# Turning the stacks of context keys and of half the query heads by DMA in a decoder block with two attentions and a mixture of experts

## The chip, the cores and the metric

The kernel runs on one core of one Trainium2 chip. The metric is the device time of one execution in microseconds (us). Before the change the median of three runs was 359.88 us (359.69 to 360.05).

## The reference

One decoder block works on x of shape 4 batches x 256 tokens x 256 channels, in float32:

```python
x = x + attn(layernorm(x), w_attn, w_proj, norm_w)            # causal, 16 query heads of 16, 4 key heads, rope
x = x + xattn(layernorm(x), ctx, q_w, k_img_w, v_img_w, o_w)  # 16 heads of 16 over 256 context tokens
x = x + ffn(layernorm(x))                                     # 8 experts of 176, top 2, and a shared one of 352
```

Self-attention: `qkv = x @ w_attn`; rope on q and k; softmax of q·k/4 under the causal mask; the product with v; the projection `w_proj`; an RMS norm with a weight. Cross-attention: q and k are linear maps with bias and an RMS norm over all 256 channels, each with a weight; softmax of q·k/4 over all 256 context tokens; times v; the output map with bias. (The context has 256 tokens and all of them fall to the image part; the text part is empty.) The feed-forward part has a router softmax, its top two experts by their weights, `silu(gate) * up` for every expert, and the sum of the down products with the shared expert's.

## The kernel before, in words

All five engines run one list of steps each. The lists are written out as text in `PLAN` (lines 40 and on), one for the tensor, vector, scalar, gpsimd and sync engine; a token such as `x_m3.1` is step `x_m`, number 3, of batch 1. Each engine takes its list strictly in order; a step waits on semaphores for what it reads. `BANKS` gives for every result of TensorE which of seven PSUM banks it takes, in TensorE's order; the eighth bank sums the down products. So the order is fixed ahead: an engine that waits doesn't do later work meanwhile.

A batch passes through three stages. Four batches are interleaved: while batch b is in cross-attention, batch b+1 is in self-attention, and the feed-forward steps of the batch before are laid between the attention steps.

**Float32 dot products from bf16.** A head has 16 channels. To get float32-like products from bf16 matmuls, every value is cut in three bf16 parts (high, middle, low), and six copies of the 16 channels stand side by side: 96 columns, `SW = 6 * HD`. The positions differ between queries and keys so that one matmul over 96 rows sums the six products that matter. The stack is built on token rows: ScalarE writes the high part three times (`high`, line 543), POOL or VectorE subtracts it (`rest`, line 440), ScalarE writes the middle part twice (`middle`, line 551), and POOL or VectorE writes the low part (`low`, line 448). `stack` holds 128 tokens x 2 tiles x 16 heads x 96 columns; it is used in turn by the self queries (`q`), the context keys (`ck`) and the cross queries (`xq`). `stack_k` holds the four self key heads.

**Turning the stacks.** For the scores the 96 columns must lie on partitions. Steps `self_T`, `ctx_T` and `x_T` do this on TensorE (`unstack`, line 1033): each of the four groups of a batch transposes 4 heads x 2 token tiles, eight transposes into one PSUM bank. Then the step of the same name on VectorE (groups 0 and 2) or ScalarE (groups 1 and 3) copies 96 x 1024 bf16 out of the bank (`move`, line 432) into `QT` (queries) or `KT_x` (context keys). That is twelve group steps per batch, and one more, `self_Tk`, for the self keys. In all there are 48 groups on the shared stack.

**Maxima and scores.** Steps `self_m`, `x_m` (lines 1050 to 1052 and 1062) form the scores of one head with queries on partitions, and VectorE takes the row maximum (lines 816 and 818). POOL cuts the maxima of eight heads into three bf16 parts (`parted`, lines 687 to 693), TensorE turns them (`self_nm`, `x_nm`, line 1074), VectorE copies them to `mT` (line 829), and a DMA of the sync engine puts them as rows 96 to 98 into `QT` (line 473). The keys' rows 96 to 127 hold -1, the queries' rows 99 to 127 hold 0, so that the second product over all 128 rows (steps `self_s`, `x_s`, lines 1091 to 1098) gives score minus maximum with keys on partitions. ScalarE takes the exponential (line 571) into one of `PSLOTS = 6` slots of `prob`. Steps `self_v`, `x_v` (line 1120) multiply four heads with their values; a slot is free again when the group of four that used it is done. Steps `self_o`, `x_o` (line 1132), a projection, and the norms close the stage.

`QT` is shared by all eight attention cores (self or cross of a batch), so it's rewritten only after the scores that read it.

**Feed-forward.** `F` steps (line 978) are 12 matmuls of 128 x 256 each, `D` steps (line 1197) are six; 14 of each per batch.

**Sync engine.** Its list has the loads of x and of the 20 pieces of weights (`W`, through two staging places), the identity, the 16 placements of maxima and the stores.

## Time and profile before

| what | before |
|---|---|
| median of 3 runs | 359.88 us |
| the profiled execution | 359.89 us, its span 358.1 us |
| TensorE busy | 324.7 us, 91% of the span |
| VectorE busy | 254.4 us, 71% |
| ScalarE busy | 207.7 us, 58% |
| GpSimd busy | 191.1 us, 53% |
| mean granted TensorE clock | 0.988 of full speed |
| TensorE's share of the chain that ended last | 79% |

The profiler records one execution; its span runs from the first to the last instruction, and 1.8 us of the execution's time lie around it. In the rows PE is TensorE's matmuls, PEld its weight loads, DVE is VectorE, ACT ScalarE, POOL GpSimd, and SPq the sync engine's issue of DMAs. A matmul's recorded duration holds its latency, so matmuls that follow each other closely overlap in the record; the distance between their starts is what each costs TensorE. The chain is followed back from the last instruction to whatever released each step.

### The profile page before, as it was taken

To read this page: it belongs to the slowest core of one execution; us is meant where nothing else is said; L and a number is where in the kernel's file an instruction comes from. 1 tells how busy PE (TensorE), PEld (TensorE's weight loads), DVE (VectorE), ACT (ScalarE), POOL (GpSimd) and SP (SyncE) were. 2 spreads that over 40 slices of the span, in tenths; PEclk is the share of its full clock that TensorE was granted. 3 is DMA by queue.
4 is the path that set the end of the run, shared out by engine and by line. 5 is a ranking of instruction groups with operands and counts; after the bars stand their busy time and mean duration, and the time that the engine had idled before them with its cause. 6 is when DMAs were issued, how large, how long until landed. Compare 5 with 4: busy or idle time off the path is not lost.

```text
span 358.1 us, 8397 instructions
## 1 busy us (share of the span) xinstructions
PE 324.7 (91%) x3108; PEld 276.4 (77%) x3108; DVE 254.4 (71%) x659; ACT 207.7 (58%) x449; POOL 191.1 (53%) x326
## 2 busy tenths in 40 slices
PE   1489797749999999999999999999999999999994
PEld 0477486636679888678978998889887889898993
DVE  3569479887969979987965698788953665266432
ACT  3443976575987684877478438758166424344441
POOL 6756789875766713407353443625245326455753
PEclk9999989998999999999999999999999999999998
DMA  8324140432210000000000000000000000000000
GB/s 264 117 58 132 49 136 5 110 91 73 89 31 3 12 21 2 4 4 3 1 3 2 3 2 31 3 0 2 1 5 2 3 29 2 2 0 33 0 2 29
DMA packets 9052, 12.18 MB, mean 34 GB/s; under 512 B 1468, under 2 KB 7324, under 8 KB 9012
## 3 DMA queue, kind: packets, MB, share of 16 engines
q1 hardware_dynamic: 7392, 9.48, 8.8%
q10 hardware_dynamic: 1620, 2.17, 2.0%
q8 instruction: 25, 0.41, 0.5%
q14 instruction: 15, 0.12, 0.1%
HBM read 10.40 MB, written 1.05 MB: 32 GB/s over the span
## 4 chain that ended last, share of the span: by engine, by line
PE 79%; DVE 8%; POOL 4%; ACT 4%; issue 3%; DMA 1%; POOLq 0%; DVEq 0%; ACTq 0%
PE bank L978 33%; PE bank L1197 10%; PE bank L1033 7%; PE bank L1120 6%; PE bank L1062 3%; PE bank L1001 3%; PE bank L1132 2%; PE bank L1097 2%; PE bank L1050 2%; PE bank L1184 2%; PE bank L1091 2%; ACT prob L571 2%; PE bank L1098 2%; PE bank L1052 2%; DVE xn L741 1%
## 5 line engine op out<-in xcount | busy, mean ns | idle before, releaser
L571 ACT ACTIVATE prob<-bank 128x384 f32<-128x384 f32 (+1 forms) x128 | 62.2, 556 | 23.9 <-PE bank L1094 12.4
L672 POOL TENSOR_TENSOR act_l<-stage,act_h 128x256 fp32r<-128x256 f32 (+1 forms) x56 | 41.5, 744 | 38.8 <-ACT act_h L604 38.5
L943 DVE SCALAR_TENSOR_TENSOR stage<-stage,bank 128x256 f32<-128x256 f32 (+1 forms) x56 | 23.2, 417 | 39.2 <-ACT stage L590 38.8
L678 POOL TENSOR_TENSOR stage<-stage 128x256 f32<-128x256 f32 x44 | 32.5, 741 | 30.3 <-DVE stage L948 24.4
L604 ACT CAST act_h<-stage 128x256 fp32r<-128x256 f32 (+1 forms) x56 | 22.6, 408 | 33.2 <-PE bank L1197 22.7
L818 DVE TENSOR_REDUCE mx<-bank 128x2 f32<-128x512 f32 x64 | 39.8, 677 | 2.9 <-PE bank L1062 2.8
L590 ACT ACTIVATE stage<-bank 128x256 f32<-128x256 f32 (+1 forms) x56 | 21.6, 388 | 25.5 <-PE bank L978 14.9
L1197 PE MATMUL bank<-wd_h,act_h 128*128 128x256 f32 (+1 forms) x112 | 34.0, 304 | 1.7 <-POOL act_l L672 1.7
L816 DVE TENSOR_REDUCE mx<-bank 128x3 f32<-128x384 f32 x64 | 32.4, 548 | 3.6 <-PE bank L1052 3.5
L978 PE MATMUL bank<-fT_h,wg_h 128*128 128x256 f32 (+1 forms) x112 | 34.1, 305 | 0.5 <-DVE fT_l L749 0.5
L1033 PE MATMUL bank<-identb,stack 128*96 128x128 bf16 x384 | 29.5, 231 | 4.8 <-DVE stack L448 3.4
L1033 PEld LDWEIGHTS bank<-identb,stack 128*96 128x96 bf16 x384 | 26.5, 132 | 7.4 <-DVE stack L448 3.6
L1197 PE MATMUL bank<-wd_l,act_h 128*128 128x256 f32 (+1 forms) x112 | 31.6, 282 | 0.0
L1197 PE MATMUL bank<-wd_h,act_l 128*128 128x256 f32 (+1 forms) x112 | 31.5, 281 | 0.0
L978 PE MATMUL bank<-fT_l,wg_h 128*128 128x256 f32 (+1 forms) x112 | 31.4, 280 | 0.0
L978 PE MATMUL bank<-fT_h,wg_l 128*128 128x256 f32 (+1 forms) x112 | 31.3, 280 | 0.0
L978 PE MATMUL bank<-fT_h,wu_l 128*128 128x256 f32 (+1 forms) x112 | 31.3, 279 | 0.0
L978 PE MATMUL bank<-fT_h,wu_h 128*128 128x256 f32 (+1 forms) x112 | 31.2, 279 | 0.0
L978 PE MATMUL bank<-fT_l,wu_h 128*128 128x256 f32 (+1 forms) x112 | 31.2, 278 | 0.0
L978 PEld LDWEIGHTS bank<-fT_h,wg_h 128*128 128x128 f32 (+1 forms) x112 | 20.9, 187 | 5.3 <-issue 4.3
L1197 PEld LDWEIGHTS bank<-wd_h,act_h 128*128 128x128 f32 (+1 forms) x112 | 21.2, 189 | 3.8 <-issue 2.0
L948 DVE SCALAR_TENSOR_TENSOR stage<-stage,bank 128x256 f32<-128x256 f32 (+1 forms) x56 | 23.1, 416 | 1.2
(185 smaller groups left out, 1012.2 us busy)
## 6 DMA issues: line engine op xcount, KB each, us to landing
stage<-in_wg SPq DMA_DIRECT2D x4, 442.0 KB, 3.3
stage<-in_wu SPq DMA_DIRECT2D x4, 440.0 KB, 3.3
stage<-in_wd SPq DMA_DIRECT2D x4, 384.0 KB, 3.2
x_res<-in_x SPq DMA_DIRECT2D x4, 256.0 KB, 4.7
rot<-in_ctxT ACTq DMA_DIRECT2D x4, 256.0 KB, 2.7
out<-x_res SPq DMA_DIRECT2D x4, 256.0 KB, 2.2
rows<-in_rows ACTq DMA_DIRECT2D x1, 896.0 KB, 7.0
stage<-in_w_attn SPq DMA_DIRECT2D x1, 384.0 KB, 3.5
```

What stands on the lines that cost most here:

```text
L571: A.activation(prob[:, prob_turn[kind + "_s", b, h], 0:width], banks[kind + "_s", b, h][:, 0:width], ACT.Exp, scale=HD ** -0.5)\
L590: A.activation(act[0:r, n % 2], banks["F", b, n][0:r, 0:S], ACT.Tanh, scale=0.5).then_inc(tanh_ready.sem, 1)
L604: A.copy(act_p[0][0:r, m % 2], act[0:r, m % 2]).then_inc(ah_ready.sem, 1)
L672: L.tensor_tensor(act_p[1][0:r, m % 2], act[0:r, m % 2], act_p[0][0:r, m % 2], ALU.subtract).then_inc(al_ready.sem, 1)
L678: L.tensor_tensor(act[:, n % 2], act[:, n % 2], cb[:, c // 2 % 2, c % 2 * S:(c % 2 + 1) * S], ALU.mult).then_inc(fc_ready.sem, 1)
L816: ins = V.tensor_reduce(mx[:, :, h], ps[:, 0:3 * P].rearrange("p (b k) -> p b k", k=P), AX.X, ALU.max)
L818: ins = V.tensor_reduce(mx[:, 0:TT, h], two(ps[:]), AX.X, ALU.max)
L943: V.scalar_tensor_tensor(part, part, 1.0, g, ALU.add, ALU.mult).then_inc(fa_ready.sem, 1)
L948: V.scalar_tensor_tensor(part, part, 0.5, u, ALU.mult, ALU.mult).then_inc(fb_ready.sem, 1)
L978: ins = e.matmul(out, lhs[i][:, c, lcols], rhs[j][:, c, rcols], start=n == 0, stop=n == len(todo) - 1, skip_group_check=True)
L1033: ins = e.transpose(heads_of(st, b, g)[:, h, tile(t)], stk[:, t, 4 * g + h, :], identb[:])
L1197: ins = e.matmul(two(Y[:])[:, t], act_p[ai][0:r, m % 2, tile(t)], wd[wi][0:r, c, :], start=m == 0 and t == 0 and i == 0, stop=m == NCH - 1 ...
```

## The change

Who turns which group:

| step | batch 0 | batches 1, 2, 3 |
|---|---|---|
| `self_T` groups 0, 1 | TensorE | TensorE |
| `self_T` groups 2, 3 | TensorE | DMA (`self_D1`, `self_D3`) |
| `ctx_T` groups 0 to 3 | DMA (`ctx_D0` to `ctx_D3`) | the same |
| `x_T` groups 0, 1 | TensorE | TensorE |
| `x_T` groups 2, 3 | DMA (`x_D1`, `x_D3`) | the same |

- A new step on the sync engine issues `dma_start_transpose` from `stack` to `QT` or `KT_x`. Number n is token tile n // 2 and half n % 2 of the heads. One DMA turns one tile of eight heads: 128 partitions x 1024 bf16, which is eight blocks of 128 x 128 and 256 KB. There are 6 for the self queries, 16 for the context keys and 8 for the cross queries: 30.
- It waits for the low part of its tile, and with tile 0 for the last score of the core before that reads the place it writes to.
- The stack gets 128 columns per head instead of 96. The 32 spare columns are set to -1 once, by a VectorE memset of the whole stack ahead of its list (128 x 2048 as f32); the memset of `KT_x`'s rows (32 x 2048) goes, and so does POOL's of `QT`'s rows 96 to 127. The rows 96 to 98 of the queries still get the maxima by the same DMA. The scores are now products over 99 rows (`SK = SW + 3`), not 128.
- `prob` has five slots instead of six, which pays for the wider stack.
- Rewriting the stack waits for the DMAs that read it (`unstacked`), and the maxima of groups 2 and 3 wait for the DMA's semaphore (`group_ready`).
- 30 group steps of TensorE (240 transposes) and their 30 copies (15 on VectorE, 15 on ScalarE) are gone. All five lists and `BANKS` are written anew. In the new TensorE list all scores of self-attention of batch b+1 stand ahead of `x_T0` of batch b, where before some stood among the `x_m` steps.

```diff
@@ -28,7 +28,8 @@
 LN_EPS, RMS_EPS = 1e-5, 1e-6
 MASKED = -3.0e38
 SW = 6 * HD
-PSLOTS = 6
+SK = SW + 3
+PSLOTS = 5
 VW = 32
 VC = HD + 1
 Q_BIAS, K_BIAS, V_BIAS, O_BIAS, Q_NORM, K_NORM, A_NORM = range(7)
...
-        self_s2.1 self_s3.1 xq.0 self_v0.1 self_m13.1 self_m14.1 self_s4.1 self_s5.1 self_s6.1 self_s7.1 self_m15.1 self_v1.1 self_nm1.1 x_T0.0 x_T1.0
-        self_s8.1 self_s9.1 x_m0.0 x_m1.0 x_m2.0 x_m3.0 x_m4.0 x_m5.0 x_m6.0 x_m7.0 self_s10.1 self_s11.1 x_T2.0 self_s12.1 self_v2.1 x_m8.0 x_m9.0
-        x_m10.0 x_m11.0 self_s13.1 self_s14.1 self_s15.1 x_T3.0 self_Tk.2 x_nm0.0 self_v3.1 x_m12.0 x_m13.0 x_m14.0 x_m15.0 self_o0.1 self_o1.1 x_s0.0
+        self_s5.1 self_s6.1 self_v0.1 self_nm1.1 ln1_T.0 self_s7.1 self_v1.1 xq.0 self_s8.1 self_s9.1 self_s10.1 self_s11.1 self_s12.1 self_s13.1
+        self_s14.1 self_s15.1 self_v2.1 x_T0.0 x_T1.0 x_m0.0 x_m1.0 x_m2.0 x_m3.0 x_m4.0 x_m5.0 x_m6.0 x_m7.0 self_v3.1 x_m8.0 x_m9.0 x_m10.0
+        self_o0.1 self_o1.1 x_m11.0 x_m12.0 self_y.1 x_m13.0 x_nm0.0 self_Tk.2 x_m14.0 self_proj.1 x_m15.0 x_s0.0 x_s1.0 x_s2.0 x_s3.0 self_T0.2
...
     "sync": """
-        x_load.0 W0.0 ident.0 x_load.1 W1.0 x_load.2 x_load.3 W2.0 W3.0 W4.0 W5.0 self_nm0.0 W6.0 W7.0 self_nm1.0 W8.0 W9.0 W10.0 W11.0 self_nm0.1
-        W12.0 W13.0 self_nm1.1 W14.0 W15.0 W16.0 x_nm0.0 W17.0 x_nm1.0 W18.0 W19.0 self_nm0.2 self_nm1.2 x_nm0.1 x_nm1.1 self_nm0.3 self_nm1.3 x_nm0.2
-        store.0 x_nm1.2 x_nm0.3 x_nm1.3 store.1 store.2 store.3""",
+        x_load.0 W0.0 ident.0 x_load.1 x_load.2 W1.0 x_load.3 W2.0 W3.0 W4.0 W5.0 W6.0 self_nm0.0 self_nm1.0 W7.0 W8.0 self_D1.1 self_D3.1 W9.0 W10.0
+        ctx_D0.0 ctx_D1.0 ctx_D2.0 self_nm0.1 ctx_D3.0 W11.0 W12.0 self_nm1.1 W13.0 W14.0 x_D1.0 x_D3.0 W15.0 W16.0 x_nm0.0 W17.0 W18.0 x_nm1.0 W19.0
+        self_D1.2 self_D3.2 self_nm0.2 ctx_D0.1 ctx_D1.1 ctx_D2.1 ctx_D3.1 self_nm1.2 x_D1.1 x_D3.1 x_nm0.1 x_nm1.1 self_D1.3 self_D3.3 self_nm0.3
+        ctx_D0.2 ctx_D1.2 ctx_D2.2 ctx_D3.2 self_nm1.3 x_D1.2 x_D3.2 x_nm0.2 store.0 x_nm1.2 ctx_D0.3 ctx_D1.3 ctx_D2.3 ctx_D3.3 x_D1.3 x_D3.3 x_nm0.3
+        store.1 x_nm1.3 store.2 store.3""",
 }
...
-        if self.before[key] is not None:
-            e.wait_ge(*self.before[key])
+        before = self.before[key]
+        for signal in before if isinstance(before, list) else [before]:
+            if signal is not None:
+                e.wait_ge(*signal)
...
+class Moves:
+
+
+    def __init__(self, step, sems):
+        self.done = {}
+        for engine, sem in sems.items():
+            n = 0
+            for name, number, b in tokens(engine):
+                if name == step:
+                    n += 1
+                    self.done[b, number] = sem, n
+
+    def __call__(self, b, g):
+        return self.done[b, g]
+
+
+class Turned:
+
+
+    def __init__(self, step, half, sem):
+        self.sem, self.batches, self.before = sem, [b for name, number, b in tokens("sync") if name == step and number == half], {}
+
+    def __contains__(self, b):
+        return b in self.batches
+
+    def __call__(self, b):
+        return self.sem, 32 * (self.batches.index(b) + 1)
+
+    def wait_free(self, e, b):
+        if self.before[b] is not None:
+            e.wait_ge(*self.before[b])
 
...
-        stack = sb("stack", [P, TT, NH, SW], BF16)
+
+        stack_all = sb("stack", [P, TT, NH * P], BF16)
+        stack = stack_all[:].rearrange("p t (h c) -> p t h c", c=P)[:, :, :, 0:SW]
         stack_k = sb("stack_k", [P, TT, NKV, SW], BF16)
 
         QT = sb("QT", [P, NH, S], BF16)
...
-        QTs_ready, QTx_ready, KTx_ready = ((sig(n + "_even_ready", 2), sig(n + "_odd_ready", 2)) for n in ("QTs", "QTx", "KTx"))
+        moved = {st: Moves(st, {"vector": sem(st + "_by_vector"), "scalar": sem(st + "_by_scalar")}) for st in ("self_T", "ctx_T", "x_T")}
+        turned = {st: [Turned(st[:-1] + "D", half, sem(f"{st}_turned{half}")) for half in range(2)] for st in moved}
+        stack_const = sem("stack_const")
...
-        stack_turn = Shared("scalar", {n: lambda b, s=s: banks.ready(s, b, 3) for n, s in
+        def unstacked(st):
+
+            return lambda b: [turned[st][half](b) if b in turned[st][half] else banks.ready(st, b, 2 * half + 1) for half in range(2)]
+
+        def group_ready(st, b, g):
+            return turned[st][g // 2](b) if b in turned[st][g // 2] else moved[st](b, g)
+
+
+        cores = [(name[:-2], b) for name, number, b in tokens("tensor") if name in ("self_s", "x_s") and number == 0]
+        cross = [c for c in cores if c[0] == "x"]
+
+        for st in turned:
+            for half in range(2):
+                for b in turned[st][half].batches:
+                    turns, this = (cross, ("x", b)) if st == "ctx_T" else (cores, (st[:-2], b))
+                    i = turns.index(this)
+                    turned[st][half].before[b] = banks.ready(turns[i - 1][0] + "_s", turns[i - 1][1], (half + 1) * NH // 2 - 1) if i else None
+
+        stack_turn = Shared("scalar", {n: unstacked(s) for n, s in
                                        (("q_hi", "self_T"), ("ck_hi", "ctx_T"), ("xq_hi", "x_T"))})
...
         def move(st, copy, e):
-            dst, signals = GROUPED[st]
+            dst, _ = GROUPED[st]
 
             def step(b, g):
                 e.wait_ge(*banks.ready(st, b, g))
-                copy(dst[0:SW, 4 * g:4 * g + 4], heads_of(st, b, g)).then_inc(signals[g % 2].sem, 1)
+                copy(dst[0:SW, 4 * g:4 * g + 4], heads_of(st, b, g)).then_inc(moved[st](b, g)[0], 1)
             return step
...
+            def turn(st):
+                dst, which = GROUPED[st]
+
+                def step(b, n):
+                    t, half = divmod(n, 2)
+                    h0 = half * NH // 2
+                    if t == 0:
+                        turned[st][half].wait_free(sp, b)
+                    sp.wait_ge(*low_ready[which](b, t + 1))
+                    sp.dma_start_transpose(dst[:, h0:h0 + NH // 2, t * P:(t + 1) * P], stack_all[:, t, h0 * P:(h0 + NH // 2) * P])\
+                        .then_inc(turned[st][half].sem, 16)
+                return step
+
+            program("sync", {"self_D": turn("self_T"), "ctx_D": turn("ctx_T"), "x_D": turn("x_T"), "W": weight, "self_nm": place_maxima("self"), "x_nm": place_maxima("x"), "store": store, "x_load": load_x,
                              "ident": load_identity})
...
                     if t == 0 and which != "k":
+                        e.wait_ge(stack_const, 1)
                         stack_turn.wait_free(e, which + "_hi", b)
...
             e.wait_ge(pool_const, 2)
-            L.memset(KT_s[SW:P].bitcast(F32), minus_one_twice).then_inc(pool_const, 1)
+            L.memset(KT_s[SW:SK].bitcast(F32), minus_one_twice).then_inc(pool_const, 1)
             e.wait_ge(pool_const, 3)
-            L.memset(QT[SW:P].bitcast(F32), 0.0).then_inc(pool_const, 1)
-            e.wait_ge(pool_const, 4)
...
-                V.memset(KT_x[SW:P].bitcast(F32), minus_one_twice).then_inc(cross_const, 1)
                 e.wait_ge(rows_loaded, 16)
                 V.tensor_tensor(rows[:, K_NORM], rows[:, K_NORM], rows[:, Q_NORM], ALU.mult).then_inc(cross_const, 1)
 
+            V.memset(stack_all[:].bitcast(F32), minus_one_twice).then_inc(stack_const, 1)
...
-                    e.wait_ge(*QTs_ready[g % 2](b, g // 2 + 1))
+                    e.wait_ge(*group_ready("self_T", b, g))
-                    e.wait_ge(*QTx_ready[g % 2](b, g // 2 + 1))
-                    e.wait_ge(*KTx_ready[g % 2](b, g // 2 + 1))
+                    e.wait_ge(*group_ready("x_T", b, g))
+                    e.wait_ge(*group_ready("ctx_T", b, g))
...
-                        kT = KT_s[:, h // GQ]
+                        kT, qT = KT_s[0:SK, h // GQ], QT[0:SK, h]
-                        e.matmul(ps[:, 0:S], kT[:, 0:P], QT[:, h, :], start=False, stop=False, skip_group_check=True)
-                        ins = e.matmul(ps[:, S:S + P], kT[:, P:S], QT[:, h, P:S], start=False, stop=True, skip_group_check=True)
+                        e.matmul(ps[:, 0:S], kT[:, 0:P], qT, start=False, stop=False, skip_group_check=True)
+                        ins = e.matmul(ps[:, S:S + P], kT[:, P:S], qT[:, P:S], start=False, stop=True, skip_group_check=True)
                     else:
-                        kT = KT_x[:, h]
-                        e.matmul(ps[:, 0:S], kT[:, 0:P], QT[:, h, :], start=True, stop=True, skip_group_check=True)
-                        ins = e.matmul(ps[:, S:2 * S], kT[:, P:S], QT[:, h, :], start=True, stop=True, skip_group_check=True)
+                        kT, qT = KT_x[0:SK, h], QT[0:SK, h]
+                        e.matmul(ps[:, 0:S], kT[:, 0:P], qT, start=True, stop=True, skip_group_check=True)
+                        ins = e.matmul(ps[:, S:2 * S], kT[:, P:S], qT, start=True, stop=True, skip_group_check=True)
```

## Rows read from the trace of the kernel before

**Rows 1.** The page: the span, and TensorE's busy time.
```profile
span 358.1 us, 8397 instructions
PE 324.7 (91%) x3108; PEld 276.4 (77%) x3108; DVE 254.4 (71%) x659; ACT 207.7 (58%) x449; POOL 191.1 (53%) x326
```

**Rows 2.** Busy time of each engine in three stretches; columns in line one.
```profile
core 0: us, PE busy (x) PEld busy (x) DVE busy (x) ACT busy (x) POOL busy (x), PEclk, DMA share, GB/s
40.00:80.00 40.00, 28.84 (x304) 23.24 (x301) 30.10 (x70) 28.74 (x59) 32.79 (x50) 0.95 0.29 84
80.00:340.00 260.00, 257.31 (x2500) 220.79 (x2501) 192.43 (x509) 155.68 (x344) 123.62 (x213) 0.99 0.04 13
340.00:358.10 18.10, 13.12 (x102) 11.76 (x100) 5.44 (x13) 5.47 (x14) 8.71 (x12) 0.95 0.04 15
```

**Rows 3.** The same view for line 1033 alone: TensorE, then its weight loads.
```profile
0.00:80.00 80.00, 9.88 (x114) 9.28 (x115) 0.98 0.35 106
80.00:260.00 180.00, 21.95 (x304) 19.67 (x304) 0.99 0.05 15
```

**Rows 4.** The chain that ended last: shares by engine and line.
```profile
PE 79%; DVE 8%; POOL 4%; ACT 4%; issue 3%; DMA 1%; POOLq 0%; DVEq 0%; ACTq 0%
PE bank L978 33%; PE bank L1197 10%; PE bank L1033 7%; PE bank L1120 6%; PE bank L1062 3%; PE bank L1001 3%; PE bank L1132 2%; PE bank L1097 2%; PE bank L1050 2%; PE bank L1184 2%; PE bank L1091 2%; ACT prob L571 2%; PE bank L1098 2%; PE bank L1052 2%; DVE xn L741 1%
```

**Rows 5.** Pieces of that chain in time: start us, us, what.
```profile
47.73 2.48 PE bank L1033 x32
...
74.55 0.83 ACT wu_h L496
...
79.85 1.94 PE bank L1033 x16
...
247.79 1.79 PE bank L1033 x32
```

**Rows 6.** Line 432, the copies: durations ns min/median/max; who waited, us and times.
```profile
L432 DVE COPY QT<-bank x16: 675/686/689, 20.6 to 250.1; 96x1024 bf16<-96x1024 bf16 x16
L432 ACT COPY QT<-bank x16: 999/1008/1044, 21.4 to 249.6; 96x1024 bf16<-96x1024 bf16 x16
...
  PEld bank L1062: 0.9, 3
```

**Rows 7.** The page's groups: row maxima (818, 816), exponentials (571).
```profile
L571 ACT ACTIVATE prob<-bank 128x384 f32<-128x384 f32 (+1 forms) x128 | 62.2, 556 | 23.9 <-PE bank L1094 12.4
...
L818 DVE TENSOR_REDUCE mx<-bank 128x2 f32<-128x512 f32 x64 | 39.8, 677 | 2.9 <-PE bank L1062 2.8
...
L816 DVE TENSOR_REDUCE mx<-bank 128x3 f32<-128x384 f32 x64 | 32.4, 548 | 3.6 <-PE bank L1052 3.5
```

**Rows 8.** ScalarE waiting for a slot of prob: total us, times, longest.
```profile
ACT prob L571 <- PE bank L1120: 2.5, 5, 0.9
```

**Rows 9.** Timeline of ScalarE, then TensorE, in batch 0's first heads.
```profile
35.10 2.62 ACT L571 ACTIVATE prob<-bank 128x384 f32<-128x384 f32 x6 [0.43 <-PE bank L1094]
...
37.23 0.85 PE L1120 MATMUL bank<-prob,V_s 128*17 128x256 f32 x16
```

**Rows 10.** The page's DMA rows: queue packets, MB, share; an issue's KB and us.
```profile
q1 hardware_dynamic: 7392, 9.48, 8.8%
...
out<-x_res SPq DMA_DIRECT2D x4, 256.0 KB, 2.2
```

**Rows 11.** Line 473, the placing of maxima, and the first product that reads one.
```profile
L473 SPq DMA_DIRECT2D QT<-mT x16: 698/716/901, 31.0 to 264.1; - x16
...
34.62 0.28 PE L1091 MATMUL bank<-mask_k,identb 128*128 128x256 bf16 x1
```

**Rows 12.** VectorE: first reductions of the first cross-attention.
```profile
83.39 3.08 DVE L818 TENSOR_REDUCE mx<-bank 128x2 f32<-128x512 f32 x5 [1.73 <-PE bank L1062]
```

**Rows 13.** The key memset, and VectorE's first instruction with the idle time before.
```profile
L956 DVE MEMSET KT_x<- x1: 1765/1765/1765, 15.0 to 15.0; 32x2048 f32 x1
...
3.59 0.75 DVE L728 BATCH_NORM_STATS2 bn<-x_res 128x6 f32<-128x256 f32 x2 [3.59 <-DMA x_res<-in_x]
```

203 lines of the change are left out of this document (99 added, 104 removed).

## The prediction

> **What bounds the kernel now.** I read the page's head first: TensorE is busy 91% of the span, the next engine 71% [rows 1]. A share over the whole span hides its stages, so I read the busy time by stretches next [rows 2]. From 80 to 340 us TensorE is busy 257.3 of 260.0 us, VectorE 192.4, ScalarE 155.7. Between 40 and 80 us it's different: TensorE is idle for 11.2 of 40 us, and its clock is 0.95 of full. The edges, before 40 us and after 340 us, belong to the loads, the first batch and the last down products, which the change hardly touches. The chain of waits agrees: 79% of it is TensorE's, and line 1033, the turning of the stacks, is 7% of the span [rows 4]. So a matmul taken away after 80 us should shorten the kernel by what it costs TensorE in issue, and one taken away before 80 us only where it stands on the chain.
>
> The profiled execution took 359.89 us for its span of 358.1; the median is 359.88. I work from 359.9 and leave the 1.8 us around the span as they are.
>
> **The transposes removed.** Thirty groups of eight go: 6 of the self queries, 16 of the context keys, 8 of the cross queries, 240 transposes. How much one costs has two readings. In a close run 32 take 1.79 us, 56 ns each [rows 5]. By stretches, line 1033's busy time from 80 to 260 us is 21.95 us for 304, 72 ns each [rows 3]; that has the latency at the end of each run in it, which mostly, not always, lies beside the next step. Before 80 us, 114 transposes are recorded. All 40 of batch 0's self-attention stay there; of batch 1's 40, 16 go, and 32 of the context go. So 48 are removed before 80 us and 192 after it. After 80 us that is 192 x 56 ns = 10.8 us to 192 x 72 ns = 13.9 us. I take the middle, 12.3 us.
>
> Before 80 us the average is 9.88 / 114 = 87 ns, so 48 are worth 4.2 us at most, and nothing if all of them lie in TensorE's idle time. Of the run of 32 at 47.7 us, which is on the chain with 2.48 us, the half goes [rows 5]. The other groups there stand beside waits of other engines: the chain then passes a weight cast on ScalarE at 74.55 us. I take 2.0 us. What is late next in this stretch is that chain through casts and stack building, which the change leaves as it is. A shorter gap would also give back some of the slow clock: the run of 16 at 79.85 us, right after the longest gap, took 1.94 us, where the run of 32 took 1.79. I count nothing for that.
>
> **The copies removed.** Thirty copies of 96 x 1024 go: 15 on VectorE at 0.69 us, 10 us in all, and 15 on ScalarE at 1.01 us, 15 us in all [rows 6]. Neither engine is the bound after 80 us; beside TensorE's work they are hidden. Where maxima of the cross-attention wait for the copy, the first matmul waited 0.9 us in three places [rows 6], and the reductions of VectorE follow each other without a gap there [rows 12]. So the gain lies between 0 and about 3 us (the 0.9 us, and 0.69 us in each of three cross-attentions that VectorE paces). I take 1.0 us.
>
> **The DMAs added.** The trace has no transposing DMA. The nearest row by size is a store of 256 KB, which lands 2.2 us after its issue [rows 10]; by kind, the placing of maxima from SBUF to SBUF: its first issue at 31.0 us was read by the product at 34.62 us, so it landed in at most 3.6 us [rows 11]. What counts for the path is the pair `D1`, `D3` of the queries, because TensorE may start head 8's maximum only when both have landed, while heads 0 to 7 still come through TensorE. The cover of the cross pair: from the first transposes of `x_T0` at 79.85 us to the first reduction at 83.39 us is 3.5 us [rows 5, 12], and eight reductions of 0.677 us are 5.4 [rows 7]: 8.9 us. Of the self pair: eight reductions of 0.548 us are 4.4 [rows 7], 16 transposes at 56 ns are 0.9 [rows 5] and ScalarE's copy is 1.0 [rows 6]: 6.3 us. The context's four DMAs have far longer in the list.
>
> What does a pair take? Below: two times 256 KB at the queue's rate. The queue's packets took 8.8% of 16 engines' span, 504 us of one engine for 9.48 MB, so all 16 move 301 KB per us: 1.7 us, and 2.2 us to land: 3.9 us. Above: one token's 128 columns of a head are 256 bytes, a pair has 2048 such pieces, and at the queue's 68 ns per packet on 16 engines that is 8.7 us, with the landing 10.9 us. At the lower end nothing waits. At the upper the self pair is 4.6 us late three times and the cross pair 2.0 us late four times, 22 us. I take about 5.5 us for a pair, near the row of the same size, and 0.5 us for a pair that is late now and then. (The Trainium skill, "Advanced Engine Details and Errata", section "X-Bar Transpose (TRN2)", says that transposing DMAs are as fast as ordinary ones on this chip. By that the pair would be at my lower end and this term nothing; no row here shows it.)
>
> On the sync engine, 30 issues are added. Ones that wait hold what is listed behind them: the self pair waits for the last score of the core before, and weights and placements of maxima are behind it. Weights are only needed by the feed-forward steps later, and each placement belongs to heads that come after the pair's own wait, so I take nothing, up to a landing's 2.2 us for each of the 14 placements from batch 1 on in the bad case of slow DMAs (below).
>
> **What the pair's wait forces.** `x_D1` writes over the self queries of heads 8 to 15, so all 16 self scores of the next batch now stand ahead of `x_T0`. Before, some exponentials lay beside the cross reductions. From batch 1 on there are feed-forward steps to fill with; for batch 0's cross-attention there are none. Eight exponentials of 0.556 us [rows 7] are 4.4 us: the cost is between 0 and 4.4, and I take 1.0 us, since TensorE has the scores, values and output steps to do meanwhile.
>
> **Five slots.** With six places, the exponentials of heads 4 and 5 go ahead while heads 0 to 3 are multiplied with values; now only head 4's does. In batch 0, six exponentials ran in one piece from 35.10 to 37.72 us while the first group's product stood at 37.23 to 38.08 us [rows 9]. With five slots the sixth would have waited till 38.1, some 0.9 us. ScalarE's waits for a slot total 2.5 us now [rows 8]. There are 24 groups with a following group in their core; at one exponential each the upper bound is 24 x 0.556 = 13.3 us, the lower is 0 wherever ScalarE has other work or isn't awaited. As it is busy only 60% after 80 us [rows 2], I take 1.5 us.
>
> **At nothing.** The memset of the whole stack is 2048 f32 per partition, as the one of `KT_x` that took 1.77 us [rows 13]; VectorE is idle for its first 3.59 us, so it's hidden, and uncovered it would cost 1.8 us. Its predecessor at 15.0 us goes, which was off the chain. Products over 99 rows instead of 128 stream the same columns: nothing. The new orders and banks: nothing on average, and by what a bad or good place is worth, 3 us either way.
>
> **Sum.** 359.9 - 12.3 - 2.0 - 1.0 + 0.5 + 1.0 + 1.5 = 347.6 us. With the smaller and larger ends of the likely terms this case has a range of 340 to 353 us.
>
> **Rivals.**
>
> *The gap closes too (B).* The new order may fill the 11.2 us of idle TensorE between 40 and 80 us; ctx turning no longer needs banks and copies in it. For it: 10 + 15 us of copies less on the two engines that feed this stretch. Against: the chain there is casts and stack building. If about 8 us of it go beside the removed work, 339 us.
>
> *The slots and the order eat it (C).* Slots at half their bound (6.7 us) and the lost overlap at 2.5 us, in place of 1.5 and 1.0: 347.6 + 6.7 = 354 us, spread from 350 to 361. For it: batches 0 and 1 have little filler. Against: few slot waits now.
>
> *The DMA turns block by block (D), the slower side.* If one DMA is not spread but handled as eight blocks, each at the 0.716 us that the sync engine's queue takes for a placement [rows 11], it takes 5.7 us, a pair 11.5, and with the rest of a landing (3.6 - 0.7) 14.4 us. The cross pair is then 5.5 us late four times and the self pair 8.1 us three times, 46 us; TensorE works strictly in order, so filler behind the wait doesn't help, only what stands between. With two thirds of it on the path, the time is 347.6 + 31 = 379 us. It decides from a pair time of about 7 us on; gain and loss balance near 10 us (12.3 us of lateness in seven places is 1.8 each, on a mean cover of 7.8). For it: no row shows such a DMA. Against: the rows of plain ones are at 2 to 4 us. (The Trainium skill, "VectorE: DVE Perf Modes", section "The three transpose paths", gives 1309 ns for one 128 x 128 bf16 block by DMA against 390 ns on TensorE. If eight blocks follow one another at that, an instruction is 10.5 us, a pair 21 us, and the kernel would be over 400 us. TensorE's own figure is far from the trace's 56 ns in a close run, so such figures may be of single ones, and I keep the chance of this case low.)
>
> **How the numbers follow.** A (347.6): 0.58. B (339): 0.12. C (354): 0.15, of it 0.11 faster, 0.03 within 0.2% and 0.01 slower. D (379): 0.15, of it 0.01 within. About 0.2% is what a measurement of this kernel can tell from no change. Faster: 0.58 + 0.12 + 0.11 = 0.81; same 0.04; slower 0.15. The range for 8 in 10 goes from 336 us (into B) to 358 us (most of C); what is left out is D and the rims of B and C.
>
> **What would show it.** TensorE's busy time should fall to about 308 us (240 x 56 to 77 ns less), line 1033 to 176 records; VectorE's by 10 us and ScalarE's by 15. The DMA rows should show 30 new issues of the sync engine landing in 3 to 5 us, and no wait of TensorE at heads 8 for them. ScalarE's waits for line 1120 show the slots: under 5 us if I am right, 10 or more for C. TensorE's idle time from 40 to 80 us tells B. What would prove me wrong is a wait of the first maximum of head 8 on a DMA of 2 us or more in most cores, or TensorE's idle time after 80 us above 10 us.

## The result and the profile after

The kernel after the change takes 355.29 us (median of 6 runs, 353.30 to 355.81), the one before, on the same chip, 359.97 us (6 runs, 359.62 to 361.18). The ratio is 0.9854, interval 0.9828 to 0.9880: faster by 1.5%, 4.7 us. The forecast was 12.3 us. The profiled execution of after is its shortest (353.30 us for a span of 351.5); the five others lie between 354.8 and 355.8 us. So the traces compared below show 6.6 us, of which the medians confirm 4.7.

The page of after, against [rows 1, 4, 10]: the span, the busy times, the sync engine's queue (packets, MB, share of 16 engines), and the chain that ended last by engine.

```profile
span 351.5 us, 7938 instructions
PE 313.4 (89%) x2868; PEld 260.9 (74%) x2868; DVE 242.0 (69%) x644; ACT 194.4 (55%) x434; POOL 188.6 (54%) x325
...
q1 hardware_dynamic: 39072, 17.35, 19.9%
...
PE 72%; DVE 15%; ACT 5%; POOL 4%; issue 3%; DMA 1%; ACTq 0%; POOLq 0%; DVEq 0%
```

Everything that was to be removed is gone: 240 matmuls, 12.4 us of VectorE, 13.3 us of ScalarE. But TensorE's busy time fell by 11.3 us and the span by 6.6: the rest became idle time. TensorE's share of the chain fell from 79% to 72%, VectorE's rose from 8% to 15%.

The same stretches as [rows 2], after:

```profile
core 0: us, PE busy (x) PEld busy (x) DVE busy (x) ACT busy (x) POOL busy (x), PEclk, DMA share, GB/s
40.00:80.00 40.00, 29.04 (x312) 21.85 (x311) 28.70 (x68) 28.57 (x61) 31.12 (x46) 0.96 0.55 136
80.00:340.00 260.00, 252.66 (x2310) 212.07 (x2309) 184.73 (x501) 145.39 (x334) 126.44 (x220) 0.99 0.16 35
```

Two things are to be seen. Between 40 and 80 us TensorE is idle for 11.0 us, before 11.2: the gap didn't close. And after 80 us there are 7.3 us of idle TensorE where there were 2.7.

To see where time is won and lost, I matched TensorE's steps of the kernels by their names and counted, for each time, the work common to all of them that had been started (us of issue, from the start times in the traces; 284.3 us in all). A step counts whole from its first matmul on, so an entry can be off by one step's length, some 1.5 us. After minus before, in us of work; the other columns belong to experiments below:

| by (us) | after | 1: old lists, left out | 3: new lists, left out, six slots | 6: context alone | 12: after, one wait |
|---|---|---|---|---|---|
| 60 | +2.3 | 0.0 | +0.8 | 0.0 | +2.3 |
| 80 | +3.8 | 0.0 | +2.9 | 0.0 | +4.1 |
| 100 | +2.2 | 0.0 | +0.5 | 0.0 | +3.1 |
| 120 | -0.9 | 0.0 | -1.1 | 0.0 | +0.8 |
| 140 | +1.8 | 0.0 | +1.8 | 0.0 | +3.2 |
| 180 | +2.9 | +1.8 | +1.3 | +1.6 | +4.4 |
| 250 | +5.3 | +3.7 | +4.3 | +3.7 | +6.7 |
| 320 | +6.4 | +4.2 | +5.7 | +3.5 | +6.4 |

After is 3.8 us ahead at 80 us, is no longer ahead at 120 us (counted matmul by matmul, its lead goes from some 3 us to nothing), and wins from there on. The loss falls in batch 0's cross-attention. The same 40 us, of before, then of after:

```profile
80.00:120.00 40.00, 38.98 (x408) 30.41 (x409) 34.42 (x80) 29.77 (x60) 26.43 (x47) 0.96 0.16 47
```

```profile
80.00:120.00 40.00, 35.59 (x322) 25.95 (x321) 31.81 (x72) 25.07 (x52) 25.91 (x48) 0.91 0.39 86
```

TensorE is idle for 4.4 us in them, where it was for 1.0, and its granted clock is lower. Waits of after (total us, times, longest), against [rows 8]; line 640 is the exponential, 1187 the product with the values:

```profile
ACT prob L640 <- PE bank L1187: 7.6, 9, 1.6
...
PE bank L1187 <- ACT prob L640: 5.5, 7, 2.0
```

ScalarE's waits for a slot grew from 2.5 to 7.6 us, and TensorE's for an exponential from 2.7 us (three times) to 5.5. No wait on a transposing DMA stands in after's list of waits. The issues of that DMA, line 550 (ns min/median/max on the sync engine; then us to landing):

```profile
L550 SPq DMA_TRANSPOSE KT_x<-stack x16: 1251/1300/2449, 54.6 to 243.8; - x16
L550 SPq DMA_TRANSPOSE QT<-stack x14: 1232/1257/2099, 45.0 to 252.6; - x14
...
who waited for it (us, times):
...
DMA to landing us min/median/max: 2.7/2.8/4.3
```

Under "who waited for it" there is nothing.

### The profile page after: what moved, and what is told of

Its sections match the earlier page's. It is cut to its first block, busy times and chain, and to the rows that moved or that the text cites. A ratio compares the mean times of both kernels' runs of the same rounds, so it can differ in the third digit from the quotient of the medians.

```text
span 351.5 us, 7938 instructions
## 1 busy us (share of the span) xinstructions
PE 313.4 (89%) x2868; PEld 260.9 (74%) x2868; DVE 242.0 (69%) x644; ACT 194.4 (55%) x434; POOL 188.6 (54%) x325
## 3 DMA queue, kind: packets, MB, share of 16 engines
q1 hardware_dynamic: 39072, 17.35, 19.9%
HBM read 10.40 MB, written 1.05 MB: 33 GB/s over the span
## 4 chain that ended last, share of the span: by engine, by line
PE 72%; DVE 15%; ACT 5%; POOL 4%; issue 3%; DMA 1%; ACTq 0%; POOLq 0%; DVEq 0%
PE bank L1045 31%; PE bank L1264 11%; PE bank L1187 7%; DVE mx L885 4%; PE bank L1129 3%; PE bank L1100 3%; DVE mx L883 3%; ACT prob L640 3%; PE bank L1068 2%; PE bank L1251 2%; PE bank L1164 2%; PE bank L1158 2%; PE bank L1165 1%; PE bank L1199 1%; PE bank L1117 1%
## 5 line engine op out<-in xcount | busy, mean ns | idle before, releaser
L902 DVE COPY oT<-bank 128x256 f32<-128x256 f32 x32 | 13.5, 421 | 16.4 <-PE bank L1187 15.8
L1100 PE MATMUL bank<-identb,stack 128*96 128x128 bf16 x144 | 12.6, 246 | 10.5 <-POOL stack L503 5.8
```

The lines of the kernel that those rows point to most:

```text
L1100: ins = e.transpose(heads_of(st, b, g)[:, h, tile(t)], stk[:, t, 4 * g + h, :], identb[:])
```

## Experiments

The questions were: do the DMAs cost anything; is a transpose worth its issue time; what do the forced order and the five slots cost; which engine paces what is left. Each ratio is to the kernel before on the same chip (medians there 360.06 to 361.15 us). The intervals reach 0.15 to 0.4% to either side, 0.5 to 1.3 us. "Left out" means that the thirty groups which after turns by DMA aren't turned at all: constants stand in their place.

### 1 to 3: the transposes left out, with old and new lists

```diff
 # 1: old lists, PSLOTS = 6: the thirty groups' tokens struck from the tensor, vector and scalar lists
-        ... ctx_T0.0 ... ctx_T1.0 ctx_T2.0 ctx_T3.0 ... x_T2.0 ... x_T3.0 ... self_T2.1 ... self_T3.1 ...
+            V.memset(KT_x[:] ...)      L.memset(QT[:] ...)
 # 2: new lists, PSLOTS = 5: no self_D, ctx_D, x_D on the sync engine; 3: the same with PSLOTS = 6
```

> The lists and six slots of before; the turning of the 30 groups that the change moved is left out altogether (240 transposes and 30 copies; the places hold constants, so the attention outputs are not the reference's; no DMA instead). Theory 'the removed work is worth little where it stood' (W): ratio to before 0.98 to 0.99, 353 to 357 us, since the kernel around it waits on other engines and the waits grow. Theory 'the removed work is worth its issue time, the rest of the change loses it' (O): 0.96 to 0.965, 345 to 348 us.

> The new lists and five slots, the DMAs left out and nothing in their place (constants as in the run before). Theory 'the DMAs cost nothing on the path' : same as the changed kernel within 0.5 us, 355 us. Theory 'the DMAs hold up loads, placements or maxima': faster than the changed kernel by 2 us or more.

> As the run before, with six slots. Theory 'slots' : 2 to 5 us faster than with five, since ScalarE waited 7.6 us for a slot in the changed kernel and 2.5 before. Theory 'order': within 1 us of the run with five; the sixth place isn't used where the order was made for five.

Measured: 1 takes 356.50 us, ratio 0.9892 (0.9872 to 0.9912), -4.1 us. 2 takes 356.12 us, 0.9877 (0.9857 to 0.9898), -4.5 us. 3 takes 353.85 us, 0.9836 (0.9814 to 0.9858), -6.8 us.

The first is the finding of this case. Here are all savings and none of the costs, no DMA, no forced order, no lost slot, and 240 transposes with 30 copies bring 4.1 us, 17 ns for each transpose, not 56 to 72. That is the first of the two expectations. From the page of 1:

```profile
PE 315.3 (89%) x2868; PEld 264.2 (74%) x2868; DVE 244.1 (69%) x644; ACT 194.8 (55%) x434; POOL 191.5 (54%) x326
```

and its stretches:

```profile
40.00:80.00 40.00, 29.39 (x269) 22.46 (x267) 27.78 (x69) 26.07 (x56) 33.37 (x52) 0.87 0.28 83
80.00:340.00 260.00, 251.99 (x2337) 212.96 (x2338) 186.81 (x502) 147.98 (x337) 125.48 (x216) 0.99 0.04 13
```

TensorE's idle time after 80 us rose from 2.7 to 8.0 us, with no step added. Its work stood at 0.0 against before until past 140 us (table above). And from 40 to 80 us there is as much busy time as before with fewer matmuls, at a granted clock of 0.87 instead of 0.95. The clock isn't what kept the gain small: executions of before and of 1 with nearly the same mean granted clock over the span (0.974 to 0.976) lie at 360.4 to 361.2 and at 356.5 to 356.6 us, again some 4 us apart.

From 2 to 3 the sixth slot is worth 2.3 us by the medians. A part of that may be the clock: three of 2's four executions had a mean granted clock of 0.966, three of 3's five had 0.985. At 0.985 the two are 1.8 to 2.0 us apart, at 0.966 0.4 to 1.4 us. From 2 to after come the thirty DMAs, and the ratio doesn't get worse (0.9877 to 0.9854). This comparison has a flaw: in 1, 2 and 3 a larger memset of the keys runs on VectorE from 14.8 to 15.0 us on, beside a subtraction on GpSimd that then takes 2.21 us (in 2) where its median is 0.68, and the first transposes start at 20.02 us, in after at 19.00 (in 3 at 19.95, in 1 at 19.87 against 18.64 before). In 1 this delay is made up by 60 us. So from 2 to after the thirty DMAs cost between nothing and about that 1 us; the intervals, a quarter of a per cent on either ratio, leave 1 us more either way. The subtraction in 2:

```profile
15.34 2.21 POOL L494 TENSOR_TENSOR rot<-rot,stack 128x256 f32<-128x256 f32 x1
```

### 8: the transposes issued twice

```diff
-                    for h in range(4):
+                    twice = st == "ctx_T" or (st == "x_T" and g >= 2) or (st == "self_T" and g >= 2 and b)
+                    for h in list(range(4)) * (2 if twice else 1):
```

> The kernel before with the 240 transposes of the 30 groups issued twice (same result). Theory 'TensorE's issue is the bound after 80 us': 12 to 14 us slower (240 x 56 ns). Theory 'other engines and latencies set the pace of the attention stretches': 4 to 8 us slower.

Measured: 371.03 us, ratio 1.0292 (1.0275 to 1.0310), +11.0 us for the same 240 transposes, 46 ns each.

```profile
PE 337.6 (91%) x3348; PEld 290.6 (79%) x3348; DVE 256.2 (69%) x659; ACT 209.0 (57%) x449; POOL 190.8 (52%) x326
```

That lies between the two expectations, nearer to the first. So the price per transpose that I read from the trace (56 ns) was a fifth too high for adding, and three times too high for taking away. My reading: the lists of before have their waits filled almost exactly; one more transpose lies on top, one less leaves a hole.

### 6: only the context keys by DMA, old lists, six slots

```diff
-        ... ctx_T0.0 ... ctx_T3.0 ...                      # tensor, vector, scalar
+        ... ctx_D0.0 ctx_D1.0 ctx_D2.0 ctx_D3.0 ...        # sync; all four batches
-        sel_exp = sb("sel_exp", [3 * E, NEC, P], BF16)     # room for the wide stack beside six slots:
+        sel_exp = sb("sel_exp", [P, 6, P], BF16)           # small tensors share partitions, mask_k goes
```

> Only the context keys are turned by DMA (16 DMAs; 128 transposes and 16 copies gone), in the lists of before with those steps taken out, with six slots. The self scores stay among the cross maxima. Theory 'work removed in an old list is worth a third of its issue time' : 357.5 to 358.5 us of 360, ratio 0.993 to 0.995. Theory 'the forced order ate the gain of the change': as good as the changed kernel or better, ratio under 0.986.

Measured: 357.87 us, ratio 0.9930 (0.9914 to 0.9947), -2.2 us for 128 transposes. This is the kernel in which the hole can be seen, as its lists are the old ones but for the struck groups. TensorE in it, from 57 to 67 us (start us, us, what, idle before and releaser):

```profile
57.50 0.41 PE L1046 MATMUL bank<-wqkv_h,xT_h 128*128 128x384 f32 x1 [0.90 <-DVE xT_l L815]
...
60.23 0.28 PE L1142 MATMUL bank<-identb,mp 128*24 128x128 bf16 x2 [0.40 <-POOL mp L761]
62.10 0.35 PE L1046 MATMUL bank<-wkv_h,cT_h 128*128 128x256 f32 x1 [1.59 <-DVE sel_exp L895]
...
63.88 0.41 PE L1046 MATMUL bank<-wkv_l,cT_h 128*128 128x256 f32 x1
...
65.66 1.11 PE L1069 MATMUL bank<-ident,xn 128*128 128x128 f32 x4 [0.59 <-DVE xn L807]
66.56 0.42 PE L1118 MATMUL bank<-mask_q,identb 128*128 128x256 bf16 x1
```

and in the kernel before:

```profile
57.30 0.65 PE L1033 MATMUL bank<-identb,stack 128*96 128x128 bf16 x8 [0.70 <-POOL stack L448]
...
60.62 0.28 PE L1074 MATMUL bank<-identb,mp 128*24 128x128 bf16 x2 [0.54 <-POOL mp L693]
60.84 1.09 PE L1033 MATMUL bank<-identb,stack 128*96 128x128 bf16 x16
62.58 0.65 PE L1033 MATMUL bank<-identb,stack 128*96 128x128 bf16 x8 [0.65 <-ACT KT_x L432]
63.04 0.36 PE L978 MATMUL bank<-wkv_h,cT_h 128*128 128x256 f32 x1
...
66.08 0.66 PE L1001 MATMUL bank<-ident,xn 128*128 128x128 f32 x4 [1.08 <-DVE xn L741]
66.57 0.27 PE L1050 MATMUL bank<-mask_q,identb 128*128 128x256 bf16 x1
```

Thirty-two transposes are gone in these 10 us, 1.8 us at 56 ns each, and the mask product behind them starts at 66.56 us instead of 66.57. TensorE waits 3.5 us here for VectorE and GpSimd (0.90, 0.40, 1.59 and 0.59), where it waited 3.0 us (0.70, 0.54, 0.65 and 1.08). The product of the context (`wkv`) does start 0.94 us earlier, but from 62.7 us on matmuls take 0.41 us each where they took 0.28, and the lead is used up by 66.6 us. So in this stretch longer waits take the smaller part and slower matmuls the larger one. The granted clock is 1.00 (2.4 GHz) up to 62 us and 0.50 (1.2 GHz) from 64 to 68; before it fell, TensorE had been busy for 0.28 us in the 2 us from 60 to 62, where the kernel before, which kept 1.00, was busy for 1.39. The stretch from 50 to 70 us, first of before, then of 6:

```profile
50.00:70.00 20.00, 16.05 (x151) 13.31 (x149) 19.29 (x47) 13.21 (x24) 16.80 (x24) 1.00 0.30 90
```

```profile
50.00:70.00 20.00, 16.32 (x118) 13.39 (x116) 18.42 (x45) 10.68 (x20) 16.18 (x24) 0.83 0.53 143
```

The clock is 1.00 against 0.83, and 33 matmuls less take 0.3 us more. The transposes' absence alone doesn't decide the clock, though: in kernel 10 below the same stretch holds even fewer matmuls and keeps 1.00.

```profile
50.00:70.00 20.00, 13.84 (x113) 11.22 (x115) 14.65 (x43) 10.33 (x23) 17.47 (x26) 1.00 0.30 92
```

Kernel 6 also has sixteen transposing DMAs and its small tensors packed, which 1 has not; 1 has the same 17 ns a transpose. After 170 us, where feed-forward steps stand between the chains, kernel 6 does get ahead: +1.6 to +3.7 us in the table (+2.2 at the end, counted matmul by matmul; its span is 2.3 us shorter).

### 11: only the later groups left out

```diff
 # as 1, but fourteen groups only (112 transposes): ctx_T of batches 2 and 3, x_T2 and x_T3 of batches 2 and 3, self_T2, self_T3 of batch 3
```

> The old lists; only the groups that stand late are left out: the context's and the cross groups 2 and 3 of batches 2 and 3, the self groups 2 and 3 of batch 3 (14 groups, 112 transposes and 14 copies, from about 160 us on). 112 x 56 ns are 6.3 us. Theory 'the gain of the removed work comes from the second half alone': 3.5 to 4.5 us faster than before, as much as all 30 groups gave. Theory 'it comes evenly': 1.5 to 2.5 us.

Measured: 358.58 us, ratio 0.9953 (0.9931 to 0.9975), -2.0 us for 112, 18 ns each; the other 128 are worth the rest of 4.1, 2.1 us, 16 ns each. The intervals are too wide to tell the two prices apart. Late transposes don't bring nearly their issue time (6.3 us) either.

### 9 and 10: row maxima over a quarter of the columns

```diff
-  V.tensor_reduce(mx[:, 0:TT, h], two(ps[:]), AX.X, ALU.max)
+  V.tensor_reduce(mx[:, 0:TT, h], two(ps[:])[:, :, 0:S // 4], AX.X, ALU.max)      # the self maxima in the same way; 10: kernel 1 with this
```

> The kernel before, with every row maximum taken over a quarter of the columns (the maxima are not the true ones; all else runs as it is). VectorE's 128 reductions of 0.55 and 0.68 us get some 0.35 us shorter each, 45 us less of busy time, while TensorE's work stays. Theory 'VectorE's pace sets the first half of the span': 8 to 15 us faster. Theory 'TensorE's issue bounds the kernel': under 3 us faster.

> The old lists with the turning of the 30 groups left out (as the first run) and the maxima over a quarter of the columns. Theory 'VectorE hid the gain of the removed transposes': it's faster than the quarter-maxima run by 9 to 13 us, where the same removal gave 4.1 us with full maxima. Theory 'latency chains and the written order hide it': by 4 to 6 us again.

Measured: 9 takes 358.19 us, 0.9920 (0.9896 to 0.9944), -2.4 us. 10 takes 354.62 us, 0.9826 (0.9803 to 0.9849), -6.0 us. The page of 9:

```profile
PE 322.0 (90%) x3108; PEld 276.2 (78%) x3108; DVE 219.0 (61%) x659; ACT 207.5 (58%) x449; POOL 190.8 (54%) x326
...
L818 DVE TENSOR_REDUCE mx<-bank 128x2 f32<-128x128 f32 x64 | 15.6, 284 | 10.4 <-PE bank L1062 9.9
```

VectorE lost 35 us of its 254 and the kernel 2.4. If its load were what held the 240 transposes' gain back, 10 would have brought far more than 1 and 9 together (-4.1 and -2.4); it brought 6.0. Against 9 the left-out transposes are worth 3.6 us, just under the 4 to 6 expected if chains and order hide the gain, and far from the 9 to 13 of the other theory. So VectorE's load isn't the bound. Loads of ScalarE (58% busy) and GpSimd (53%) weren't reduced in the same way; that the waits are the latencies of chains through several engines is my reading of what is left, shown in single places only (6 above, 12 below).

### 7: the forced order alone

```diff
 # tensor list of before, batch 0; the exponentials move in the scalar list too, self_v2.1 in the vector list
-        ... self_nm1.1 x_T0.0 x_T1.0 self_s8.1 self_s9.1 x_m0.0 ... x_m7.0 self_s10.1 self_s11.1 x_T2.0 self_s12.1 self_v2.1 x_m8.0 ...
+        ... self_nm1.1 self_s8.1 self_s9.1 self_s10.1 self_s11.1 self_s12.1 self_v2.1 self_s13.1 self_s14.1 self_s15.1 x_T0.0 x_T1.0 x_m0.0 ...
```

> The kernel before with one change: the self scores 8 to 15 of batch 1, their exponentials and the values step between them stand ahead of x_T of batch 0, as the DMA pair forces. Theory 'forced order': 3 to 5 us slower. Rival 'the place has slack': within 1 us.

Measured: 364.52 us, ratio 1.0120 (1.0105 to 1.0136), +4.5 us for batch 0's order alone. TensorE's rows with the new waits (start us, us, what, idle before and releaser); line 1091 is the first product of a self score, 1062 a cross maximum's. First the wait of before at this place, then those of 7:

```profile
79.85 1.94 PE L1033 MATMUL bank<-identb,stack 128*96 128x128 bf16 x16 [3.43 <-DVE stack L448]
```

```profile
80.26 0.40 PE L1091 MATMUL bank<-mask_k,identb 128*128 128x256 bf16 x1 [3.55 <-DMA QT<-mT]
...
91.04 1.05 PE L1062 MATMUL bank<-KT_x,QT 96*128 96x256 bf16 x8 [1.74 <-DVE QT L432]
...
93.43 0.88 PE L1033 MATMUL bank<-identb,stack 128*96 128x128 bf16 x8 [1.34 <-DVE mx L818]
```

The self score of head 8 waits 3.55 us for its maxima; such waits are 0.2 us in all before. By itself this wait adds little, since TensorE was idle for 3.43 us at this place before too, for the stack. What is lost comes behind it: the eight self scores run only now, when the transposes could start as well, and these start at 85.42 us instead of 79.85. Then the cross maxima stand by themselves and wait 1.74 and 1.34 us for VectorE. In the old order each of the two steps filled the other's wait.

After has the same forced order, but not this wait: its new lists turn the maxima of heads 8 to 15 at 65.69 us (76.13 before), and the self scores start at 70.10, ahead of the gap. So the 4.5 us are the price in the old lists, not what the order costs after.

```profile
70.10 0.28 PE L1158 MATMUL bank<-mask_k,identb 128*128 128x256 bf16 x1
```

### 4 and 5: after with six slots

```diff
-PSLOTS = 5
+PSLOTS = 6
-        sel_exp = sb("sel_exp", [3 * E, NEC, P], BF16)
+        sel_exp = sb("sel_exp", [P, 6, P], BF16)             # packed as in 6
 # 5 also:
-        masks.0 rope.0 rows.0 router.0 W0.0 ...
+        masks.0 rope.0 router.0 rows.0 W0.0 ...
```

> The changed kernel with six slots (the space comes from packing small tensors: the second mask is the first one turned by exchanging the matmul's operands, two small tensors share a place, one small copy per batch is added). Theory 'slots': 350 to 353 us. Theory 'order': 354 to 356 us, as the changed kernel.

> The run with six slots again, with one more edit: the large load of the rows is issued after the router's tables, as before the change, since in the last run with six slots the second tile of x landed 3.4 us later than in the changed kernel and the whole start shifted. Theory 'six slots are worth 2 us and the late start hid them': ratio 0.982 to 0.985, 354 us where the kernel before takes 360. Theory 'the packing itself costs': 0.99 and more.

Measured: 4 takes 358.25 us, 0.9924 (0.9896 to 0.9953); 5 takes 354.73 us, 0.9852 (0.9815 to 0.9889). 4 isn't a test of the slots: dropping one small load let the load of 896 KB be issued 0.48 us earlier, and in its trace the second tile of x landed 3.4 us later than in after (10.9 us against 7.4). VectorE's first instruction on that tile waits for it, and the first product of the projection starts at 12.66 us instead of 9.46 (4, then after); the first matmul of all, which needs the identity, is only 0.4 us late:

```profile
10.90 0.75 DVE L794 BATCH_NORM_STATS2 bn<-x_res 128x6 f32<-128x256 f32 x2 [4.13 <-DMA x_res<-in_x]
...
12.66 0.66 PE L1046 MATMUL bank<-wqkv_h,xT_h 128*128 128x384 f32 x1 [4.31 <-DVE xT_l L815]
```

```profile
9.46 0.66 PE L1045 MATMUL bank<-wqkv_h,xT_h 128*128 128x384 f32 x1 [1.49 <-DVE xT_l L816]
```

5 puts that load behind the router's tables, and starts like after. It is no better than after (0.9854). So the 2.3 us of the sixth slot, seen without the DMAs, aren't seen with them. The runs of 5 lie from 352.7 to 357.7 us, too far apart to settle it: it may be that the packing costs what the slot brings.

### 12 and 13: one wait on GpSimd

In after, the step before batch 0's cross-attention is held up at 73 us. From its timeline, all engines (start us, us, what, idle before and releaser); line 868 scales the normed queries, 701 subtracts a weight's high part:

```profile
73.14 2.23 POOL L701 TENSOR_TENSOR wu_l<-stage,wu_h 128x440 fp32r<-128x440 f32 x2
73.21 2.32 DVE L868 TENSOR_SCALAR kr<-kr,rrms 128x256 f32<-128x256 f32 x2 [2.22 <-POOL rrms L735]
...
75.56 1.56 ACT L612 CAST stack<-kr 128x768 bf16<-128x768 f32 x2 [1.86 <-DVE kr L868]
...
79.05 1.94 PE L1100 MATMUL bank<-identb,stack 128*96 128x128 bf16 x16 [4.45 <-DVE stack L503]
```

VectorE's two scalings take 2.32 us; the same line's shortest takes 0.34 us, and the kernel before had 0.66 us for the two. They run beside GpSimd's two subtractions, and TensorE waits 4.45 us at the end of that chain. Before, the weight's subtractions came later and stretched two others of the chain's instructions, 0.42 us each elsewhere, to 1.30 and 0.99 (the same timeline of before, at its later time):

```profile
74.51 0.66 DVE L801 TENSOR_SCALAR kr<-kr,rrms 128x256 f32<-128x256 f32 x2
...
76.04 2.37 POOL L632 TENSOR_TENSOR wu_l<-stage,wu_h 128x440 fp32r<-128x440 f32 x2
...
76.14 1.30 DVE L440 TENSOR_TENSOR kr<-kr,stack 128x256 f32<-128x256 f32 x1 [0.38 <-ACT stack L543]
...
77.69 0.99 DVE L440 TENSOR_TENSOR kr<-kr,stack 128x256 f32<-128x256 f32 x1
```

So before paid for the collision too (1.4 us above its undisturbed times), and after a little more (1.6 us).

The edit removes no work and adds a wait:

```diff
             def weight(b, n):
+                if n == 12:
+                    e.wait_ge(*normed["xq"](0, 1))
                 e.wait_ge(wh_ready, n + 1)
 # 13: the same in kernel 5
```

> The changed kernel with one wait more and no work less: POOL's weight step 12 waits until VectorE has normed the first cross queries. In the changed kernel that POOL step (2.2 us) began 0.07 us ahead of VectorE's two norming instructions, and these took 2.32 us instead of 0.7, while TensorE was idle for 4.45 us until the stack was built. Theory 'the first cross-attention hangs on serial chains through VectorE, ScalarE and POOL, not on TensorE': 1.0 to 1.7 us faster than the changed kernel, ratio 0.981 to 0.983. Rival 'the reductions after it take it back': same as the changed kernel, 0.985.

> The same wait in the six-slot version with the loads in the order of before. If slots (2.2 us between the two left-out runs with five and six) and the wait add up, 0.977 to 0.980; if six slots again give nothing beside the DMAs, as run before, 0.981 to 0.985. It's the candidate for a version faster than both kernels.

Measured: 12 takes 352.91 us, ratio 0.9792 (0.9765 to 0.9818), whose interval doesn't touch after's (0.9828 to 0.9880). It beats both kernels: 8.2 us under the median of before beside it (361.15), and by the ratios 2.2 us under after, though the two weren't timed on the same chip. That is more than the 1.0 to 1.7 us expected. 13 takes 354.35 us, 0.9812 (0.9784 to 0.9840), about the same, so six slots bring nothing here either. The place in 12:

```profile
73.27 0.62 DVE L870 TENSOR_SCALAR kr<-kr,rrms 128x256 f32<-128x256 f32 x2 [2.22 <-POOL rrms L737]
...
73.97 2.38 POOL L703 TENSOR_TENSOR wu_l<-stage,wu_h 128x440 fp32r<-128x440 f32 x2 [0.73 <-DVE kr L870]
...
77.80 1.94 PE L1102 MATMUL bank<-identb,stack 128*96 128x128 bf16 x16 [3.14 <-DVE stack L503]
```

The scalings take 0.62 us, and TensorE starts `x_T0` at 77.80 us instead of 79.05, 1.25 us earlier. The row maxima behind it take part of that back, as the rival said: the first cross score starts at 92.34 us instead of 92.86, 0.5 us earlier. By the end of batch 0's cross-attention the lead is 2.0 us (109.16 against 111.20), but there the granted clock differs. After's row, then 12's:

```profile
108.00:112.00 4.00, 4.00 (x27) 3.35 (x26) 2.50 (x6) 2.99 (x5) 1.69 (x3) 0.61 0.01 3
```

```profile
108.00:112.00 4.00, 4.00 (x41) 3.81 (x39) 3.69 (x10) 3.53 (x6) 2.52 (x4) 1.00 0.00 0
```

So the traces show the collision go and 1.25 us with it; how much of the 2.2 us is the collision and how much the clock, which also differs between executions of one kernel (0.966 to 0.983 over the span of after, 0.971 to 0.990 of 12), stays open. Of the two profiled executions the spans are 350.8 and 351.5 us, but after's is its shortest and 12's is not far from its median, so the ratios carry the comparison.

## Why the prediction was wrong

Measured 355.29 us against 347.6. Faster, and within the range of 336 to 358, but with 4.7 us of the 12.3 forecast.

**The step that failed** is the first one, "a matmul taken away after 80 us should shorten the kernel by what it costs TensorE in issue". I read it from TensorE's 257.3 busy of 260 us [rows 2] and priced 192 transposes at 12.3 us, the earlier 48 at 2.0 and the copies at 1.0, 15.3 us in all. Kernel 1 measures all three together at 4.1 us. TensorE was 99% busy because an order written by hand lays work into waits for chains through ScalarE, VectorE, GpSimd and DMA; such a busy share says that the waits are filled, not that they have gone. Kernel 6 shows it in one place (32 transposes gone, half a microsecond more of waiting, slower matmuls, and the next step at the same time), kernel 8 the asymmetry (11.0 us to add, 4.1 to remove). That the price is low is measured; how the missing 11 us split into longer waits and slower matmuls over the whole span is not. The Trainium skill, "Perfetto Trace Analysis", section "Identifying the Most-Contended Engine", says that matmul busy share is no good measure of how near a kernel is to its limit, because matmuls are pipelined. Here the share fell from 99% to 97% of the stretch, and what misled me in it was another thing, the waits that it had covered.

**What lies under the span before 80 us.** I asked there for the chain and found 2.0 us; after 80 us I didn't ask for it, though [rows 4, 5] had the chain's pieces. That was the inconsistency: I used the strict question where the idle time was visible and dropped it where it wasn't.

**The forced order**: 1.0 us in the sum, bound 4.4. In the old lists it measured 4.5 (kernel 7), just over the bound. I counted only exponentials that lose their cover; there the self scores behind the placement of their maxima and the cross maxima lost theirs too. In after the new lists turn the self maxima 10 us earlier, so what the order costs there wasn't measured.

**Five slots**: 1.5 us in the sum, 2.3 measured without DMAs (3 against 2), of which the clock may be a part. The sign to look for was "under 5 us if I am right, 10 or more for C"; it came to 7.6, between them. With the DMAs no gain of a sixth slot was found (5, 13), so this term stays open between 0 and 2.3.

**The DMAs**: held in the main. I forecast landings of 3 to 5 us and a pair at 5.5. Landing is 2.8 us at the median, just under that, and 4.3 at most; with an issue of 1.26 us between them five of the seven query pairs are there after 4.1 to 4.2 us, near the lower end, and two after 4.8 and 5.1. Nobody waits on one; the lateness cost nothing that a trace shows, where 0.5 was counted. The rival D (block by block, 379 us) is false: an instruction of eight blocks lands 2.8 us after issue, not 7 or more. (The Trainium skill, "Advanced Engine Details and Errata", section "X-Bar Transpose (TRN2)", says that transposing DMAs are as fast as ordinary ones. The trace comes near, not all the way: 2.8 us for 256 KB where the store of 256 KB lands in 2.1 us. Eight times the 1309 ns that the Trainium skill, "VectorE: DVE Perf Modes", section "The three transpose paths", gives for one block would be 10.5 us, an estimate; the measurement decides against using that figure so.)

**The other signs.** Line 1100 has 176 records, as said. VectorE fell by 12.4 us and ScalarE by 13.3, forecast 10 and 15. TensorE's busy time fell by 11.3 us, forecast 13 to 18: that term was too large in the record as well, and slower matmuls around the waits may be a part of why (from 80 to 120 us the granted clock was 0.91, before 0.96). Rival B (the gap from 40 to 80 us closes) is false: 11.0 us idle against 11.2. Rival C, slots and order at 354 us, came nearest in time, but it kept my price for the transposes, and its two costs were seen one at a time only and not in after; its nearness is luck in the main. What I named as a proof against me, TensorE idle for over 10 us after 80 us, didn't come either: it was 7.3 us, and the sign was set too wide to warn.

**The new lists** I put at nothing. At the prices measured one at a time, the sum is -4.1 for the transposes and +4.5 for the order, both on the old lists, and +2.3 for the slots on the new ones: +2.7 us, slower than before. Measured were -4.7. The 7.4 us between would be the new lists' own, and kernel 3 against 1, -2.7 us with the forced order's 4.5 in it, points to the same 7 us. The table says where: +3.8 us by 80 us, and again after 120 us. A part of it is seen, the self maxima turned at 65.69 us, which takes away the wait that kernel 7 has. The rest is argued from differences and not shown: the new lists with the transposes back on TensorE weren't tried, and prices may not add.

**The lead lost between 80 and 120 us** (4.7 us in the table, some 3 us counted matmul by matmul) isn't taken apart by an experiment. TensorE is idle there for 4.4 us, 3.4 more than before; the longest wait is 1.95 us at 106.71 us, for an exponential; and its clock is lower. Forced order, five slots and new lists can each have a part. Kernel 12 shows that the chain ahead of this stretch held one collision of VectorE with GpSimd, 1.25 us in the trace.
